# Gated linear attention: decays moved to the front of the chunk, C and G updated beside the output, straight-line code, and 20 f16 filler matmuls a chunk

## The chip, the cores and the metric

The kernel runs on one core of a Trainium2 chip. The metric is the device time of one execution in microseconds; lower is better. Before the change three executions took 9569.42, 9572.56 and 9575.33 us, the median being 9572.56 us.

## The reference

A decoder of four layers works on 1024 tokens of width 128. Twelve sub-blocks follow one another, each with a residual and a layer norm. The change touches the first one only, a gated linear attention with 16 heads of width 64:

```python
def step(carry, inp):
    S_K, C_QV, G = carry
    q_t, k_t, v_t, aK_t, aC_t = inp
    gate_outer = aK_t[..., :, None] * aK_t[..., None, :]
    S_K_gated = gate_outer * S_K
    C_QV_prev = aC_t[..., None] * C_QV
    k_t_C = jnp.einsum('bhk,bhkv->bhv', k_t, C_QV_prev)
    G = aK_t[..., None] * G + k_t[..., :, None] * k_t_C[..., None, :]
    S_K = S_K_gated + k_t[..., :, None] * k_t[..., None, :]
    C_QV = C_QV_prev + q_t[..., :, None] * v_t[..., None, :]
    S_C = jnp.einsum('bhij,bhjv->bhiv', S_K, C_QV)
    o_t = jnp.einsum('bhk,bhkv->bhv', q_t, S_C - G)
    return ((S_K, C_QV, G), o_t)
...
x = _layernorm(x + _L0_attn_ref(x, ...), axis=-1)
```

The gates aK and aC are sigmoids of projections of x. Three states per head (S_K, C_QV, G) are carried from token to token.

## The kernel before

`l0_attn` does the recurrence in 16 chunks of 64 tokens (`NCH` = 16, `CH` = 64). Two heads share a row of 128 partitions, so there are `PR` = 8 pairs. The states live in SBUF as `St`, `C` and `G` (128 x 1024, f32; only the two diagonal 64-blocks of each pair are used). All matmuls of this part are f32. `ps` is the whole of PSUM, eight banks.

Each engine has its own program, written out by hand, and the engines wait for one another through counting semaphores (`Event`, named in the code and below). A chunk runs like this, with lines of before:

- TensorE waits for `done` (all of the last chunk's state updates), projects q and k (L3580, 16 matmuls), then v (L3583).
- VectorE copies the gates at the chunk's last token to `end` (L3760) and makes eight scaled copies `pr` of q and k (L3763). TensorE transposes three of them (L3593) and makes two sets of scores (L3599). VectorE masks them (L3766), and TensorE waits for the second mask, `b1`.
- TensorE runs a long middle: L3612 to L3627 (inner products with `C`, the values and `St`), the gate projections of the next chunk (L3567), the second scores, the output products with `C` and `G` (L3640, L3641), L3646 and L3648, and the three outer products that update the states (L3657, event `up_full`).
- When the output products are there (`o_full`), ScalarE copies them to `oT` (L3715), and GpSimd (POOL) multiplies the three states by their decays: `Sd` from `St` (L3556), and `C` and `G` in place (L3557, L3558).
- Beside this, VectorE and ScalarE make the gates of the next chunk: z (L3740), a log-sigmoid on ScalarE (L3690 to L3694), then on VectorE L3746, a running sum (L3748), two differences `dm` and `de` (L3752, L3753) and a clamp (L3755), and last the powers on ScalarE (L3699).
- TensorE projects the output (L3663). VectorE adds it to the residual (`y`, L3791), then adds the outer products to `C` and `G` (L3800). TensorE transposes `Sd` (L3669) after `y`, VectorE scales the result (L3803) and adds the last outer product (L3807), and signals `done`.

The first 15 chunks run in one hardware loop (`Fori`) on each engine, the 16th as straight code. `chain` is a semaphore on which VectorE waits for its own results.

Of the kernel before, what the change touches and what calls it, by code (L numbers as in the profile page):

```python
# [15 lines left out]
ALU = mybir.AluOpType  # L16
# [4 lines left out]
F16 = mybir.dt.float16  # L21
# [3 lines left out]
P = 128  # L25
# [9 lines left out]
BANK = 512  # L35
# [3445 lines left out]
def l0_attn(env, t):  # L3481
# [12 lines left out]
    nc, CH, PR, DH = env.nc, 64, 8, 64  # L3494
    NCH = S // CH
    QA, KA, QS, KE, KEC, QI, KS, QE = range(8)
    TOKEN_BANKS = (2, 6, 4)
    MID, INV, START, END = range(4)
    with Phase(env, "l0a") as ph:
# [10 lines left out]
        ex = ph.sb("ex", [P, 4, 2, PR, CH])  # L3510
# [6 lines left out]
        oT = ph.sb("oT", [P, PR, CH])  # L3517
        St, Sd, C, G = (ph.sb(x, [P, PR, P]) for x in ("St", "Sd", "C", "G"))
        upto, before = ph.sb("upto", [CH, CH]), ph.sb("before", [CH, CH])
        one = ph.sb("one", [P, 1])  # L3520
        end = ph.sb("end", [P, 2, PR])
        dT = ph.sb("dT", [P, S])
        ps = ph.ps("ps", [P, 8, BANK])
        n = norm_buffers(ph, ps[:, 4:6, :])
        loaded, const, made, vec, x_full, held = (ph.sem(x) for x in ("loaded", "const", "made", "vec", "x_full", "held"))
        e = {k: Event(ph, k, m) for k, m in dict(
            xc=1, proj=2, z=2, ez=1, lnz=1, d=2, ex=4, prod=8, v=1, tr=3, tc=3, pt_full=1, pt=1, b1_full=1, b1=1,
            kc_full=1, kc=1, u_full=1, ue=2, b2_full=1, b2=1, o_full=1, o=1, y_full=1, y=1, up_full=3, decay=3,
            st_full=1, exz=1, zproj=1, done=1).items()}
        with nc.Block() as block:  # L3530
# [7 lines left out]
            @block.gpsimd  # L3538
            def _(eng):
                for s in (St, C, G):  # L3540
                    eng.memset(s[:, :, :], 0.0).then_inc(const, 1)
                eng.memset(one[:, :], 1.0).then_inc(const, 1)
                for m in (upto, before):
                    eng.memset(m[:, :], 1.0).then_inc(made, 1)
                eng.memset(reset[:, :, :], 1.0).then_inc(made, 1)
                eng.wait_ge(made, 3)
                eng.memset(reset[:, :, 0:1], 0.0).then_inc(const, 1)
                for m, base in ((upto, 0), (before, -1)):
                    eng.affine_select(out=m[:, :], in_=m[:, :], compare_op=ALU.is_ge, fill=0.0, base=base,
                                      pattern=[[1, CH]], channel_multiplier=-1).then_inc(const, 1)  # L3550
                eng.wait_ge(const, 7)
                with eng.Fori(0, NCH) as c:

                    e["o_full"].wait(eng, c)
                    decay = lambda g: end[:, g, :].unsqueeze(2).to_broadcast([P, PR, P])
                    e["decay"].by(eng.tensor_tensor(Sd[:, :, :], St[:, :, :], decay(0), ALU.mult))  # L3556
                    e["decay"].by(eng.tensor_tensor(C[:, :, :], C[:, :, :], decay(1), ALU.mult))  # L3557
                    e["decay"].by(eng.tensor_tensor(G[:, :, :], G[:, :, :], decay(0), ALU.mult))  # L3558

            @block.tensor  # L3560
            def _(eng):

                def gate_projections(c):
# [5 lines left out]
                    e["zproj"].by(mm)  # L3569

                def chunk(c, last=False):
                    wide = lambda b: ps[:, b:b + 2, :].rearrange("p a (q e) -> p (a q) e", e=P)
# [91 lines left out]
                    e["y_full"].by(mm)  # L3664

                    e["y"].wait(eng, c)
                    e["decay"].wait(eng, c)
                    for p in range(PR):
                        mm = eng.transpose(wide(0)[:, p, :], Sd[:, p, :], env.ident[:, :])  # L3669
                    e["st_full"].by(mm)  # L3670

                eng.wait_ge(loaded, 48)
                eng.wait_ge(const, 7)
                gate_projections(0)
                with eng.Fori(0, NCH - 1) as c:
                    chunk(c)
# [8 lines left out]
            def _(eng):  # L3685
# [32 lines left out]

                eng.wait_ge(const, 7)
                log_gates(0)  # L3720
                powers(0)
                with eng.Fori(0, NCH - 1) as c:
                    chunk(c)
# [4 lines left out]
            def _(eng):  # L3728
                chain = Chain(eng, vec)
# [27 lines left out]
                def chunk(c, last=False):  # L3757
                    e["proj"].wait(eng, c, 1)
                    e["ex"].wait(eng, c)
                    chain.did(eng.tensor_copy(end[:, :, :], ex[:, START, :, :, CH - 1]))  # L3760
                    for k, src, kind, g in ((KA, 1, INV, 0), (KE, 1, END, 0), (QE, 0, END, 1), (QA, 0, MID, 0),
# [25 lines left out]
                    if not last:  # L3787
                        gates(c + 1)
                        logarithms(c + 1)
                    e["y_full"].wait(eng, c)  # L3790
                    e["y"].by(eng.tensor_tensor(dT[:, bass.ds(c * CH, CH)], ps[:, 1, 0:CH], env.XT[:, bass.ds(c * CH, CH)],  # L3791
                                                ALU.add))

                    wide = lambda b: ps[:, b:b + 2, :].rearrange("p a (q e) -> p (a q) e", e=P)
                    blocks = [slice(0, 64), slice(64, 128)]
                    e["decay"].wait(eng, c)
                    e["up_full"].wait(eng, c)
                    for s, bank in ((C, 4), (G, 6)):
                        for r in blocks:
                            chain.did(eng.tensor_tensor(s[r, :, r], s[r, :, r], wide(bank)[r, :, r], ALU.add))  # L3800
                    e["st_full"].wait(eng, c)
                    for r in blocks:
                        chain.did(eng.tensor_tensor(St[r, :, r], wide(0)[r, :, r],  # L3803
                                                    end[r, 0, :].unsqueeze(2).to_broadcast([64, PR, 64]), ALU.mult))
                    chain.settle()
                    for r in blocks:
                        chain.did(eng.tensor_tensor(St[r, :, r], St[r, :, r], wide(2)[r, :, r], ALU.add))  # L3807
# [4 lines left out]
                eng.wait_ge(loaded, 48)  # L3812
                eng.wait_ge(const, 7)
# [4 lines left out]
                with eng.Fori(0, NCH - 1) as c:  # L3818
                    chain.enter(c, 15)
                    chunk(c)  # L3820
                chain.leave(NCH - 1)
                chunk(NCH - 1, last=True)
# [291 lines left out]
```

## Time and profile before

| what | value |
|---|---|
| median of three executions | 9572.56 us |
| the profiled execution's own time | 9572.16 us |
| its span, first to last instruction | 9570.3 us |
| mean granted TensorE clock | 0.875 |
| TensorE busy | 7952.3 us (83%) |
| VectorE busy | 6425.7 us (67%) |
| ScalarE busy | 3579.4 us (37%) |
| GpSimd busy | 2797.6 us (29%) |

The profiled execution took 1.9 us more than its span and lies 0.4 us under the median. "Granted clock" is the share of TensorE's full rate: 1.00 is 2.4 GHz and 0.50 is 1.2 GHz. The busy shares are those of twelve sub-blocks with different limits; what a change in the first is worth has to be read in its own stretch, which ends some 12% into the span.

### The profile page before, as it was taken

Reading aid. Unit: us, or ns where it says so; the run is one execution under the profiler, and the core shown is the slowest. Engines: PE = TensorE matmul, PEld = TensorE weight load, DVE = VectorE, ACT = ScalarE, POOL = GpSimd, SP = SyncE. Lnnn points to the kernel's source line nnn. Section 1 sums busy time; section 2 is a strip of 40 time slices with the busy share of each in tenths; the row PEclk is TensorE's granted clock in tenths of the full one; section 3 lists DMA queues with packets and bytes.
Section 4 is the critical chain, followed back from the end, with each engine's and each line's share of the span. In section 5 each row is a group of like instructions: output and inputs, shape, how many; then the busy total and the mean of one; then the engine's idle time right before and its main releaser. Section 6 shows DMA issues by size and latency. Waiting matters only on the chain. (4 is left out here: it accounts for less than half of the span.)

```text
span 9570.3 us, 115092 instructions
## 1 busy us (share of the span) xinstructions
PE 7952.3 (83%) x39237; PEld 3543.8 (37%) x39237; DVE 6425.7 (67%) x9792; ACT 3579.4 (37%) x5993; POOL 2797.6 (29%) x2353
## 2 busy tenths in 40 slices
PE   7999799999778889999788799999999975577744
PEld 6887622222142233333322233333333322122343
DVE  4444478878535577777466677777777764888754
ACT  2222257767423334444233244444444432022321
POOL 1010100000000056667200266666666653000000
PEclk7555689999799999999899999999999988688856
DMA  0000000000000000000000000000000000000000
GB/s 28 0 0 0 7 12 8 8 7 6 29 1 1 3 1 2 3 1 1 14 1 0 3 2 2 2 2 2 2 2 2 2 5 5 1 1 0 1 2 10
DMA packets 27683, 42.51 MB, mean 4 GB/s; under 512 B 8139, under 2 KB 22227, under 8 KB 26484
## 3 DMA queue, kind: packets, MB, share of 16 engines
q1 hardware_dynamic: 27238, 36.99, 1.5%
q8 instruction: 229, 3.75, 0.2%
q14 instruction: 216, 1.77, 0.1%
HBM read 28.02 MB, written 0.52 MB: 3 GB/s over the span
## 5 line engine op out<-in xcount | busy, mean ns | idle before, releaser
L984 POOL TENSOR_TENSOR l2x_acc<-l2x_acc,l2x_PR 128x512 f32<-128x512 f32 (+1 forms) x1184 | 1607.1, 1381 | 702.2 <-ACT l2x_PR L1177 700.4
L1177 ACT ACTIVATE l2x_PR<-l2x_ring_b 128x512 f32<-128x512 f32 x1632 | 919.3, 598 | 1265.5 <-PE l2x_ring_b L1079 1257.5
L1252 DVE TENSOR_REDUCE l2x_mx<-l2x_ring_a 128x1 f32<-128x1024 f32 x768 | 910.5, 1215 | 278.2 <-PE l2x_ring_a L1043 268.4
L1654 DVE TENSOR_REDUCE l0xs_mx<-l0xs_ring_a 128x1 f32<-128x1024 f32 x768 | 904.7, 1219 | 243.4 <-PE l0xs_ring_a L1508 237.8
L1622 ACT ACTIVATE l0xs_PR<-l0xs_ring_b 128x512 f32<-128x512 f32 x1632 | 883.8, 601 | 441.9 <-PE l0xs_ring_b L1537 435.4
L984 POOL TENSOR_TENSOR l1x_acc<-l1x_acc,l1x_PR 128x512 f32<-128x512 f32 (+1 forms) x592 | 802.9, 1381 | 340.5 <-ACT l1x_PR L1177 339.6
L1090 PE MATMUL l2x_oacc<-l2x_PR,l2x_V 128*64 128x512 f32 x3264 | 784.5, 606 | 0.0
L1177 ACT ACTIVATE l1x_PR<-l1x_ring_b 128x512 f32<-128x512 f32 x816 | 458.0, 598 | 652.5 <-PE l1x_ring_b L1079 647.6
L1079 PE MATMUL l2x_ring_b<-l2x_qb,l2x_kb_ones 66*128 66x512 f16 x1632 | 623.8, 382 | 0.0
L1078 PE MATMUL l2x_ring_b<-l2x_qa,l2x_ka 128*128 128x512 f16 x1632 | 623.2, 382 | 0.4 <-ACT l2x_PR L1177 0.4
L1043 PE MATMUL l2x_ring_a<-l2x_ka,l2x_qa 128*128 128x512 f16 x1536 | 464.7, 384 | 137.4 <-DVE l2x_mx L1252 120.0
L2789 PE MATMUL l3s_oacc<-l3s_PR,l3s_V 128*128 128x512 f32 x816 | 463.8, 653 | 127.7 <-DVE l3s_PR L2968 127.7
L1252 DVE TENSOR_REDUCE l1x_mx<-l1x_ring_a 128x1 f32<-128x1024 f32 x384 | 454.7, 1215 | 136.6 <-PE l1x_ring_a L1043 132.1
L1537 PE MATMUL l0xs_ring_b<-l0xs_qa,l0xs_ka 26*128 26x512 f16 x1632 | 494.6, 391 | 30.7 <-ACT l0xs_PR L1622 25.7
L1904 POOL COPY l0f_w_s<-l0f_w_all 128x768 f32 x17 | 14.0, 822 | 1637.8 <-DMA l0f_w_all<-in_l0f_w 1396.4
L1325 DVE TENSOR_TENSOR l2x_acc<-l2x_acc,l2x_PR 128x512 f32<-128x512 f32 x352 | 448.2, 1273 | 43.0 <-ACT l2x_PR L1177 32.6
L1549 PE MATMUL l0xs_oacc<-l0xs_PR,l0xs_V 128*9 128x512 f32 x3264 | 459.3, 626 | 0.0
L2857 ACT ACTIVATE l3s_PR<-l3s_ring_b 128x512 f32<-128x512 f32 x408 | 243.4, 597 | 503.3 <-PE l3s_ring_b L2781 503.1
L1090 PE MATMUL l1x_oacc<-l1x_PR,l1x_V 128*64 128x512 f32 x1632 | 395.9, 611 | 0.0
L1090 PEld LDWEIGHTS l2x_oacc<-l2x_PR,l2x_V 128*64 128x64 f32 x3264 | 214.5, 137 | 441.8 <-issue 405.2
L2903 DVE MAX8 l3s_cand<-l3s_ring_a 128x8 f32<-128x128 f32 x1600 | 347.9, 281 | 19.6 <-PE l3s_ring_a L2761 16.2
L1503 PE MATMUL l0xs_ring_a<-l0xs_kh 128*128 128x512 f16 x768 | 309.3, 403 | 48.3 <-DVE l0xs_mx L1654 44.0
(799 smaller groups left out, 13942.1 us busy)
## 6 DMA issues: line engine op xcount, KB each, us to landing
l0f_w_all<-in_l0f_w SPq DMA_DIRECT2D x1, 6528.0 KB, 19.1
l1f_w_all<-in_l1f_w SPq DMA_DIRECT2D x1, 3072.0 KB, 10.0
l0a_wp<-in_l0a_w SPq DMA_DIRECT2D x1, 2560.0 KB, 8.3
l0xs_ka<-l0xs_kh SPq DMA_DIRECT2D x96, 26.0 KB
ctxT<-in_ctxT SPq DMA_DIRECT2D x1, 2448.0 KB, 15.6
l0xs_qa<-l0xs_qh SPq DMA_DIRECT2D x128, 16.0 KB
l0xs_qa<-l0xs_m_rows SPq DMA_DIRECT2D x128, 2.0 KB
l0xs_ka<-l0xs_kl SPq DMA_DIRECT2D x48, 26.0 KB
```

The source lines that it names most:

```text
L984: eng.tensor_tensor(to, to, pr, ALU.add).then_inc(summed, 1)
L1043: mm = eng.matmul(slot[:, c:c + BANK], qa[:, h % 2, t * P:(t + 1) * P], ka[:, h % 2, o + c:o + c + BANK], start=True, stop=True)
L1078: eng.matmul(slot, ka[:, h % 2, ks], qa[:, h % 2, qs], start=True, stop=False)
L1079: eng.matmul(slot, kb_ones[:, h % 2, ks], qb[:, h % 2, qs], start=False, stop=True).then_inc(s_full, 1)
L1090: eng.matmul(oacc[half, :], V[:, h % 3, i, :], PR[:, (u * nkt + i) % NP_, :], start=i < 2, stop=i >= nkt - 2).then_inc(p_free, 1)
L1177: eng.activation(PR[:, k % NP_, :], ring_b[:, k % RB, :], ACT.Exp, scale=scale).then_inc(e_ready, 1)
L1252: eng.tensor_reduce(m[:, tt, c:c + 1], slot[:, :], AX.X, ALU.max).then_inc(a_free, 1)
L1537: eng.matmul(ring_b[:, k % RB, :], ka[r, b, j * P:(j + 1) * P], qa[r, b, hf * BANK:(hf + 1) * BANK], start=True, stop=True).then_inc(s_ful ...
L1549: mm = eng.matmul(oacc[32 * g:32 * g + e, :], V[:, kt, (u // 2) * e:(u // 2 + 1) * e], PR[:, (u * NKT + i) % NP_, :], start=i < G, stop=i ...
L1622: eng.activation(PR[:, k % NP_, :], ring_b[:, k % RB, :], ACT.Exp, scale=scale).then_inc(e_ready, 1)
L1654: eng.tensor_reduce(to, slot[:, :], AX.X, ALU.max).then_inc(a_free, 1)
L2789: eng.matmul(oacc[:, hf, :], V[:, kt, :], PR[:, k % NB, :], start=(kt == 0), stop=(kt == KT - 1)).then_inc(p_free, 1)
```

## The change

- The decays no longer work in place: POOL writes `Cd`, `Gd` and `Sd`, in this order, and it does so as soon as the previous chunk is `done` and `end` is copied, that is at the front of the chunk.
- VectorE adds the outer products to `Cd` and `Gd`, giving the new `C` and `G`, before the output's `y`, and then signals `cg`.
- `done` is split. After the scaling of `St` (L3803 before) VectorE signals `st`, for which the next chunk's q and k projections wait; the transposes wait for `done`.
- The loops are written out: 16 chunks of straight code on each engine.
- `keep(n)` issues n matmuls that nobody reads: f16, 128 rows, 64 columns of weights, 512 columns moving, into the upper half of PSUM bank 7. There are 3 ahead of the first transposes, 2 ahead of the second, the third and the scores, 4 ahead of the wait for `b1`, 3 ahead of the wait for `y`, and 4 after the transposes of `Sd`: 20 a chunk.

```diff
-                with eng.Fori(0, NCH) as c:
-                    e["o_full"].wait(eng, c)
+                for c in range(NCH):
+                    e["done"].wait(eng, c)
+                    e["end"].wait(eng, c)
                     decay = lambda g: end[:, g, :].unsqueeze(2).to_broadcast([P, PR, P])
+                    e["decay"].by(eng.tensor_tensor(Cd[:, :, :], C[:, :, :], decay(1), ALU.mult))
+                    e["decay"].by(eng.tensor_tensor(Gd[:, :, :], G[:, :, :], decay(0), ALU.mult))
                     e["decay"].by(eng.tensor_tensor(Sd[:, :, :], St[:, :, :], decay(0), ALU.mult))
-                    e["decay"].by(eng.tensor_tensor(C[:, :, :], C[:, :, :], decay(1), ALU.mult))
-                    e["decay"].by(eng.tensor_tensor(G[:, :, :], G[:, :, :], decay(0), ALU.mult))
...
+                def keep(n):
+                    for _ in range(n):
+                        eng.matmul(ps[64:128, 7, :], keep16[:, 0:64], keep16[:, :], start=True, stop=True)
...
                     e["xc"].wait(eng, c)
-                    e["done"].wait(eng, c)
+                    if c > 0:
+                        e["st"].wait(eng, c - 1)
...
                     for i, k in enumerate((KA, KE, QE)):
+                        keep(3 if i == 0 else 2)
                         e["prod"].wait(eng, c, i + 1)
+                        if i == 0:
+                            e["done"].wait(eng, c)
...
+                    keep(2)
                     e["prod"].wait(eng, c)
...
+                    keep(4)
                     e["b1"].wait(eng, c)
...
+                    e["cg"].wait(eng, c)
+                    keep(3)
                     e["y"].wait(eng, c)
...
                     e["st_full"].by(mm)
+                    keep(4)
```

POOL's program for a chunk, before (the body of its loop) and after (one of 16 copies); `l0a_` is the prefix of this sub-block:

```order
L3556 TENSOR_TENSOR l0a_Sd<-l0a_St,l0a_end 128x1024 [waits l0a_o_full]
L3557 TENSOR_TENSOR l0a_C<-l0a_C,l0a_end 128x1024
L3558 TENSOR_TENSOR l0a_G<-l0a_G,l0a_end 128x1024
L3552 REGISTER_ALU
L3552 COMPARE_AND_BRANCH
```

And POOL's program after, one chunk and the front of the next (L3559 to L3561 are the decays):

```order
L3559 TENSOR_TENSOR l0a_Cd<-l0a_C,l0a_end 128x1024 [waits l0a_end,l0a_done]
L3560 TENSOR_TENSOR l0a_Gd<-l0a_G,l0a_end 128x1024
L3561 TENSOR_TENSOR l0a_Sd<-l0a_St,l0a_end 128x1024
L3559 TENSOR_TENSOR l0a_Cd<-l0a_C,l0a_end 128x1024 [waits l0a_end,l0a_done]
L3560 TENSOR_TENSOR l0a_Gd<-l0a_G,l0a_end 128x1024
```

The three multiplications have moved from the output products to the front of the chunk, and write to other buffers.

VectorE's program from the running sum to the end of the chunk, before:

```order
L3752 TENSOR_TENSOR l0a_dm<-l0a_cum 128x1024 [waits l0a_vec]
L3753 TENSOR_TENSOR l0a_de<-l0a_cum 128x1024
L50 REGISTER_ALU
L3755 TENSOR_SCALAR l0a_dm<-l0a_dm 128x1024 [waits l0a_vec]
L3791 ISA [waits l0a_y_full]
L3791 TENSOR_TENSOR l0a_dT<-l0a_ps,XT 128x64
L3478 ISA
L3800 TENSOR_TENSOR l0a_C<-l0a_C,l0a_ps 64x8x64 [waits l0a_up_full,l0a_decay]
L3800 TENSOR_TENSOR l0a_C<-l0a_C,l0a_ps 64x8x64
L3800 TENSOR_TENSOR l0a_G<-l0a_G,l0a_ps 64x8x64 x2
L3803 TENSOR_TENSOR l0a_St<-l0a_ps,l0a_end 64x8x64 [waits l0a_st_full]
L3803 TENSOR_TENSOR l0a_St<-l0a_ps,l0a_end 64x8x64
```

And after (L3814 is the update of `C` and `G`, L3818 the residual, L3822 the scaling of `St`):

```order
L3769 TENSOR_TENSOR l0a_dm<-l0a_cum 128x1024 [waits l0a_vec]
L3770 TENSOR_TENSOR l0a_de<-l0a_cum 128x1024
L3772 TENSOR_SCALAR l0a_dm<-l0a_dm 128x1024 [waits l0a_vec]
L3814 TENSOR_TENSOR l0a_C<-l0a_Cd,l0a_ps 64x8x64 [waits l0a_up_full,l0a_decay,l0a_end]
L3814 TENSOR_TENSOR l0a_C<-l0a_Cd,l0a_ps 64x8x64
L3814 TENSOR_TENSOR l0a_G<-l0a_Gd,l0a_ps 64x8x64 x2
L3818 TENSOR_TENSOR l0a_dT<-l0a_ps,XT 128x64 [waits l0a_vec,l0a_y_full]
L3822 TENSOR_TENSOR l0a_St<-l0a_ps,l0a_end 64x8x64 [waits l0a_st_full]
L3822 TENSOR_TENSOR l0a_St<-l0a_ps,l0a_end 64x8x64
```

The four updates now stand ahead of the residual, and TensorE's transposes of `Sd` are released after both.

TensorE's program at the end of a chunk and the front of the next, after (L3577 are the fillers, L3685 the transposes of `Sd`, L3589 and L3592 the projections, L3605 the transposes):

```order
L3677 MATMUL l0a_ps<-l0a_oT,l0a_wo 128x64 x7
L3577 MATMUL l0a_ps<-l0a_keep 64x512 [waits l0a_cg]
L3577 MATMUL l0a_ps<-l0a_keep 64x512 x2
L3685 MATMUL l0a_ps<-ident,l0a_Sd 128x128 [waits l0a_decay,l0a_y]
L3685 MATMUL l0a_ps<-ident,l0a_Sd 128x128 x7
L3577 MATMUL l0a_ps<-l0a_keep 64x512 x4
L3589 MATMUL l0a_ps<-l0a_xc,l0a_wp 128x64 [waits l0a_st,l0a_xc]
L3589 MATMUL l0a_ps<-l0a_xc,l0a_wp 128x64 x15
L3592 MATMUL l0a_ps<-l0a_wp,l0a_xc 64x512 x2
L3577 MATMUL l0a_ps<-l0a_keep 64x512 x3
L3605 MATMUL l0a_ps<-ident,l0a_pr 64x128 [waits l0a_prod,l0a_done]
```

Three fillers stand behind the wait for `cg`, so they can't start before `C` and `G` are updated; the next four stand behind the transposes and ahead of the wait for `st`.

## Rows read from the trace of the kernel before

**Rows 1.** The page: the granted TensorE clock in tenths, in 40 slices

```profile
PEclk7555689999799999999899999999999988688856
```

**Rows 2.** Windows, one chunk each (columns: stretch, length, busy by engine, clock, DMA)

```profile
107.36:161.04 53.68, 44.18 (x453) 38.02 (x453) 28.66 (x34) 15.08 (x15) 8.56 (x3) 0.82 0.00 0
...
878.50:950.23 71.73, 65.90 (x453) 57.88 (x453) 30.46 (x34) 15.19 (x15) 7.56 (x3) 0.55 0.00 0
950.23:1004.03 53.80, 44.30 (x453) 38.10 (x453) 28.67 (x34) 15.08 (x15) 8.57 (x3) 0.82 0.00 0
...
28.90:1136.20 1107.30, 992.11 (x7232) 868.72 (x7232) 476.68 (x543) 245.33 (x242) 122.07 (x48) 0.60 0.00 0
```

**Rows 3.** Windows inside a long chunk, same columns

```profile
600.11:601.62 1.51, 0.00 (x0) 0.00 (x0) 1.51 (x3) 0.00 (x0) 0.00 (x0) 1.00 0.00 0
...
602.50:646.14 43.64, 43.64 (x298) 39.82 (x297) 17.27 (x13) 9.67 (x10) 7.57 (x3) 0.50 0.00 0
646.14:650.26 4.12, 3.68 (x18) 3.49 (x17) 0.28 (x2) 1.66 (x2) 0.00 (x0) 0.50 0.00 0
...
656.10:663.16 7.06, 7.06 (x33) 6.94 (x34) 0.00 (x0) 0.00 (x0) 0.00 (x0) 0.50 0.00 0
...
667.35:671.83 4.48, 4.47 (x86) 4.13 (x84) 1.92 (x3) 3.30 (x4) 0.00 (x0) 1.00 0.00 0
```

**Rows 4.** Windows inside a short chunk, same columns

```profile
115.67:117.19 1.52, 0.00 (x1) 0.01 (x1) 1.52 (x3) 0.00 (x0) 0.00 (x0) 1.00 0.00 0
117.19:143.90 26.71, 26.71 (x320) 24.27 (x320) 11.69 (x12) 7.33 (x7) 7.40 (x3) 1.00 0.00 0
...
145.11:148.08 2.97, 0.00 (x1) 0.01 (x1) 2.97 (x5) 0.16 (x1) 0.00 (x0) 0.50 0.00 0
```

**Rows 5.** Timeline of short chunks, VectorE (start, length, engine, line, what)

```profile
107.56 4.87 DVE L3763 TENSOR_TENSOR l0a_pr<-l0a_ps,l0a_ex 128x512 f32<-128x512 f32 x8
...
137.87 1.60 DVE L3746 SCALAR_TENSOR_TENSOR l0a_z<-l0a_z,l0a_ez 128x1024 f32<-128x1024 f32 x1 [4.77 <-ACT l0a_ez L3694]
...
147.81 0.21 DVE L3791 TENSOR_TENSOR l0a_dT<-l0a_ps,XT 128x64 f32 x1
...
149.37 1.40 DVE L3800 TENSOR_TENSOR l0a_G<-l0a_G,l0a_ps 64x512 f32<-64x512 f32 x2
150.80 1.41 DVE L3803 TENSOR_TENSOR l0a_St<-l0a_ps,l0a_end 64x512 f32<-64x512 f32 x2
```

**Rows 6.** Timeline, VectorE, the same gate operations before the first chunk, POOL idle

```profile
43.28 1.23 DVE L3746 SCALAR_TENSOR_TENSOR l0a_z<-l0a_z,l0a_ez 128x1024 f32<-128x1024 f32 x1 [6.01 <-ACT l0a_ez L3694]
...
49.14 0.69 DVE L3755 TENSOR_SCALAR l0a_dm<-l0a_dm 128x1024 f32<-128x1024 f32 x1
```

**Rows 7.** Timeline of short chunks, TensorE

```profile
107.15 3.68 PE L3583 MATMUL l0a_ps<-l0a_wp,l0a_xc 128*64 128x512 f32 x4
110.76 2.90 PE L3593 MATMUL l0a_ps<-ident,l0a_pr 128*64 128x128 f32 x24
...
125.83 3.74 PE L3567 MATMUL l0a_ps<-l0a_xc,l0a_wp 128*128 128x64 f32 x32
...
148.08 1.97 PE L3669 MATMUL l0a_ps<-ident,l0a_Sd 128*128 128x128 f32 x8 [4.18 <-DVE l0a_dT L3791]
153.85 0.66 PE L3580 MATMUL l0a_ps<-l0a_xc,l0a_wp 128*128 128x64 f32 x2 [3.81 <-DVEq L3810]
```

**Rows 8.** Windows, TensorE alone: f16 matmuls of 512 columns back to back

```profile
3427.20:3430.60 3.40, 3.40 (x9) 0.50 0.00 0
3435.00:3438.40 3.40, 3.40 (x18) 1.00 0.00 0
```

**Rows 9.** Timeline: VectorE with one PSUM operand, and POOL at the same time

```profile
3478.53 1.23 DVE L1216 TENSOR_TENSOR l1x_ka<-l1x_ring_a,l1x_ka 64x1024 f16<-64x1024 f32 x1
...
3478.54 1.27 POOL L984 TENSOR_TENSOR l1x_acc<-l1x_acc,l1x_PR 128x512 f32<-128x512 f32 x1 [1.55 <-ACT l1x_PR L1177]
```

**Rows 10.** The DMA queues in the first loop turn, 53.79 to 107.36 us

```profile
q8 instruction: 4, 0.07, 0.6%
```

More of the change, by code:

```diff
@@ L3517, in l0_attn @@
         oT = ph.sb("oT", [P, PR, CH])
-        St, Sd, C, G = (ph.sb(x, [P, PR, P]) for x in ("St", "Sd", "C", "G"))
+        St, Sd, C, G, Cd, Gd = (ph.sb(x, [P, PR, P]) for x in ("St", "Sd", "C", "G", "Cd", "Gd"))
+        keep16 = ph.sb("keep16", [P, BANK], F16)
         upto, before = ph.sb("upto", [CH, CH]), ph.sb("before", [CH, CH])
@@ L3528, in l0_attn @@
             kc_full=1, kc=1, u_full=1, ue=2, b2_full=1, b2=1, o_full=1, o=1, y_full=1, y=1, up_full=3, decay=3,
-            st_full=1, exz=1, zproj=1, done=1).items()}
+            st_full=1, exz=1, zproj=1, end=1, cg=1, st=1, done=1).items()}
         with nc.Block() as block:
@@ L3542, in _ @@
                 eng.memset(one[:, :], 1.0).then_inc(const, 1)
+                eng.memset(keep16[:, :], 0.5).then_inc(const, 1)
                 for m in (upto, before):
@@ L3550, in _ @@
                                       pattern=[[1, CH]], channel_multiplier=-1).then_inc(const, 1)
-                eng.wait_ge(const, 7)
-                with eng.Fori(0, NCH) as c:
-                    e["o_full"].wait(eng, c)
+                eng.wait_ge(const, 8)
+                for c in range(NCH):
+                    e["done"].wait(eng, c)
+                    e["end"].wait(eng, c)
                     decay = lambda g: end[:, g, :].unsqueeze(2).to_broadcast([P, PR, P])
+                    e["decay"].by(eng.tensor_tensor(Cd[:, :, :], C[:, :, :], decay(1), ALU.mult))
+                    e["decay"].by(eng.tensor_tensor(Gd[:, :, :], G[:, :, :], decay(0), ALU.mult))
                     e["decay"].by(eng.tensor_tensor(Sd[:, :, :], St[:, :, :], decay(0), ALU.mult))
-                    e["decay"].by(eng.tensor_tensor(C[:, :, :], C[:, :, :], decay(1), ALU.mult))
-                    e["decay"].by(eng.tensor_tensor(G[:, :, :], G[:, :, :], decay(0), ALU.mult))
             @block.tensor
@@ L3670, in chunk @@
                     e["st_full"].by(mm)
+                    keep(4)
                 eng.wait_ge(loaded, 48)
-                eng.wait_ge(const, 7)
+                eng.wait_ge(const, 8)
                 gate_projections(0)
-                with eng.Fori(0, NCH - 1) as c:
+                for c in range(NCH - 1):
                     chunk(c)
@@ L3717, in chunk @@
                         powers(c + 1)
-                eng.wait_ge(const, 7)
+                eng.wait_ge(const, 8)
                 log_gates(0)
                 powers(0)
-                with eng.Fori(0, NCH - 1) as c:
+                for c in range(NCH - 1):
                     chunk(c)
@@ L3759, in chunk @@
                     e["ex"].wait(eng, c)
-                    chain.did(eng.tensor_copy(end[:, :, :], ex[:, START, :, :, CH - 1]))
+                    e["end"].by(eng.tensor_copy(end[:, :, :], ex[:, START, :, :, CH - 1]))
                     for k, src, kind, g in ((KA, 1, INV, 0), (KE, 1, END, 0), (QE, 0, END, 1), (QA, 0, MID, 0),
@@ L3789, in chunk @@
                         logarithms(c + 1)
+                    wide = lambda b: ps[:, b:b + 2, :].rearrange("p a (q e) -> p (a q) e", e=P)
+                    blocks = [slice(0, 64), slice(64, 128)]
+                    e["end"].wait(eng, c)
+                    e["decay"].wait(eng, c)
+                    e["up_full"].wait(eng, c)
+                    for s, sd, bank in ((C, Cd, 4), (G, Gd, 6)):
+                        for r in blocks:
+                            chain.did(eng.tensor_tensor(s[r, :, r], sd[r, :, r], wide(bank)[r, :, r], ALU.add))
+                    chain.settle()
+                    eng.sem_inc(e["cg"].sem, 1)
                     e["y_full"].wait(eng, c)
@@ L3792, in chunk @@
                                                 ALU.add))
[L3794 to L3800, printed above, removed]
                     e["st_full"].wait(eng, c)
@@ L3805, in chunk @@
                     chain.settle()
+                    eng.sem_inc(e["st"].sem, 1)
                     for r in blocks:
@@ L3812, in _ @@
                 eng.wait_ge(loaded, 48)
-                eng.wait_ge(const, 7)
+                eng.wait_ge(const, 8)
                 eng.sem_inc(e["done"].sem, 1)
@@ L3817, in _ @@
                 logarithms(0)
-                with eng.Fori(0, NCH - 1) as c:
-                    chain.enter(c, 15)
+                for c in range(NCH - 1):
                     chunk(c)
-                chain.leave(NCH - 1)
                 chunk(NCH - 1, last=True)
```

## The prediction

> **What bounds the kernel now.** I first read the page for TensorE's granted clock by slice. It is at full rate in most of the span but at 0.5 to 0.6 in slices 2 to 4, which is the changed sub-block [rows 1]. Windows of one chunk each then show two kinds: three of the 15 loop turns take 53.6 to 53.8 us with a mean clock of 0.82, and twelve take 71.7 to 71.8 us with 0.55; the whole part takes 1107.3 us at 0.60 [rows 2]. The work is the same (453 matmul records in either kind), so 18.06 us a chunk hang on the clock.
>
> The reader is then to look where it changes, inside a long chunk. TensorE waits 1.51 us for the second mask, b1, at clock 1.00. It starts the middle, and from 602.50 us on the clock is 0.50 for 43.64 us in which TensorE is busy all the time. It is still 0.50 in the q and k projections (7.06 us), and back at 1.00 in the transposes and scores, right behind the v projection [rows 3]. In a short chunk the same wait of 1.52 us is followed by a middle at 1.00 throughout, 26.71 us; the clock falls only in the idle time before the transposes of Sd, at about 145 us [rows 4]. The matmuls of the middle are narrow (64 or 128 columns moving, many on 64 rows): at 0.50 they do not bring the clock back, at 1.00 they keep it. What precedes a rise is the v projection with 512 columns moving on 128 rows [rows 7]. So the b1 wait decides by a little: passed three times in 15, lost twelve times.
>
> The second bound shows in a short chunk's end. TensorE ends the output projection at 143.90 us [rows 4] and waits 4.18 us for VectorE's residual [rows 7], which stands behind the gate operations (137.87 to 147.81 us) [rows 5].
>
> **The change, part by part, on a short chunk (53.68 us).**
>
> *Fillers.* Nine and eighteen f16 matmuls of 512 columns fit into 3.40 us at the two clocks, almost filling it, with starts 0.43 and 0.217 us apart [rows 8]. I take these for the fillers (theirs have 64 columns of weights, not 128; nothing in the rows prices that apart). Four stand in the b1 wait: 0.87 us at 1.00, inside 1.52 us [rows 4], so they cost nothing and leave 0.65 us idle. They are dense work in front of the very point at which the clock is lost. I expect the clock to be held there in nearly every chunk.
>
> *Front.* From v to the scores takes 3.61 + 2.83 = 6.44 us before, v at 0.50 and the 24 transposes nearly all at 1.00 [rows 7]. With v at 1.00 it is half of 3.61, 1.8 us; nine fillers add 1.95 us and the transposes stay 2.83 us, together 6.6 us: +0.2. Cover for them is the eight scaled copies on VectorE, 4.87 us from 107.56 us on [rows 5], so some of the fillers lie on the path; that is counted in the sum.
>
> *Decays first.* POOL's three operations leave the gate operations. Those take 9.94 us beside POOL (137.87 to 147.81) [rows 5] and 6.55 us without it (43.28 to 49.83) [rows 6]. They now end at 144.4 us. In their new place they run beside the scaled copies, which read one operand from PSUM: such an operation takes its usual 1.23 us with POOL active all along [rows 9], so I price the new place at 0. From the other side, had the eight copies been stretched as the gate operations were (by half), 4.87 us would grow by 2.4 us. The decays are due a whole chunk later, so their own length is covered.
>
> *C and G before y.* Each of the two updates takes 1.43 us (149.37 to 150.80) [rows 5]: 144.4 + 2.86 = 147.3 us, and some 0.1 us to the signal cg. The output projection covers none of this in a short chunk, as it ended at 143.90. The idle time is thus 3.5 us, the clock falls as before, and the three fillers behind cg run at 0.50: 1.28 us. Transposes of Sd 1.97 us [rows 7], scaling of St 1.41 us [rows 5] and some 0.25 us of signals give the next projection at 152.3 us, against 153.85: -1.6. The last addition to St (1.4 us) goes beside that projection; the four fillers (1.71 us at 0.50) end no later than the wait for st.
>
> *The projections at 1.00.* Three fillers, eight transposes and four fillers are about 4.9 us of dense work in one piece, longer than the 3.68 us of v that precede a rise. I expect the clock back by the start of the q and k projections: 7.06 us [rows 3] become 3.74 us, the same form at 1.00 [rows 7]: -3.3.
>
> *Straight code.* TensorE's instructions now come from memory in every chunk. In the first loop turn they did too (four packets on the instruction queue [rows 10]; later turns have none), and it took 53.57 us (53.79 to 107.36) against 53.68 [rows 2]. Price 0, bounds -0.2 and +0.5 us a chunk. The memset of the filler tile lies under the weight loads: 0.
>
> Chunk: 53.7 + 0.2 - 1.6 - 3.3 = 49.0 us. Fifteen of them are 735 us in place of 1022 (107.36 - 53.57 = 53.79 to 1075.77): -287. The last chunk (60.4 us, at 0.50 from its b1 wait on) gains the difference of the middles, 48.20 (601.62 to 646.14 + 3.68) [rows 3], less 26.71 [rows 4] less 3.3 for gate projections it hasn't got, and pays 1 us for fillers: -17. From the profiled 9572.2 us: 9268 us. I allow for one chunk in 15 that still loses the clock at b1 (next part: 18 us): 9286 us. The median of before is 0.4 us above the profiled execution, so this is also my number for the median.
>
> **A rule that speaks against it.** The rows show a clock of 0.50 beside a TensorE that was busy for all of 43.64 us [rows 3]. The Trainium skill (TensorE: Matmul & The Clock Gate, "What's actually happening") ties the clock to how busy the engine has recently been. By that rule a busy middle would be at 1.00 whatever stands in front, fillers in a wait of 1.5 us would decide nothing, and the time would be that of the third rival below. The trace disagrees: busy time alone did not bring it back, in twelve chunks.
>
> **Rivals.**
>
> *Lost in many chunks.* The fillers leave 0.65 us idle at b1, and the middle's matmuls are unchanged. A chunk that loses the clock there costs 71.74 - 3.3 (projections) - 1.35 (end: C and G are done at 649.1 us under the output projection, then 1.28 + 1.97 + 1.65 us to 654.75, against 656.10) + 0.2 = 67.3 us, 18 more than a held one. Half of them: 9268 + 7.5 x 18.3 = 9405 us; all: 9540. For it: twelve losses at the same place. Against: three were passed with 1.5 us wholly idle, so little was missing.
>
> *Held everywhere.* The clock doesn't fall in the last idle time either, or comes back among the first fillers: they and the Sd transposes take half, -1.6 us a chunk, 9244 us. Against it: 3.5 us idle, where a fall came after 1.2 us before [rows 4].
>
> *Fillers only cost (slower).* The clock pattern stays. A long chunk pays three fillers at 0.50 and six at 1.00 on the path at its front, 2.6 us, and gets 1.35 back at its end: +1.25, twelve times 15; the last chunk pays 3. If the moved front also costs the three short chunks their luck, 3 x 19 = 58 more: 9591 to 9648, I say 9600. It decides from the point at which no more than three chunks are short. For it: nothing in the rows shows a filler of this form holding a clock.
>
> **How the numbers follow.** Held in nearly all, 9286 us, own range 9255 to 9330: 0.68. Lost in many, 9405: 0.17. Held everywhere, 9244: 0.08. Fillers only cost, 9600: 0.07, of which 0.04 are slower by over 0.2% (19 us, about what the measurement tells from no change) and 0.03 within it. Faster is 0.68 + 0.17 + 0.08 = 0.93. Range 9240 to 9400: it takes in half of the first rival and most of the second.
>
> **What would show it.** Windows by chunk near 49 us with a clock over 0.85, fifteen alike; the middle at 1.00 and 26.7 us long; gate operations on VectorE of 6.6 us; POOL's decays beside the scaled copies, these still 4.87 us for eight; the next projection about 6 us behind the clamp, at 1.00 and 3.7 us long. I am wrong if chunks of 60 us and more are common (the clock), if the chunks are alike but over 51 us (fillers or copies on the path), or if TensorE pauses for code.

## The result and the profile after

Four executions of the changed kernel took 9264.32 to 9312.73 us, median 9286.47; the kernel before, beside them, 9572.69. The ratio is 0.9702, 95% interval 0.9675 to 0.9729. A second series with another profiled execution gave 9276.67 (five executions, 9261.33 to 9279.71) against 9563.43, ratio 0.9694 (0.9680 to 0.9707).

The page of the changed kernel: its span, and the granted clock in tenths, 40 slices, as in [rows 1].

```profile
span 9262.5 us, 115111 instructions
PEclk9998899997989999998999999999999977688856
```

Slices 2 to 4 went from 5, 5 and 5 to 9, 9 and 8 (the 6 of before is slice 5, in which its changed part ended). Next the windows, with the columns of [rows 2] (stretch, length, busy time of PE, PEld, DVE, ACT and POOL, clock, DMA): the changed part, all behind it, one chunk, and the last chunk.

```profile
29.50:843.22 813.72, 737.65 (x7552) 596.37 (x7552) 404.71 (x543) 246.96 (x242) 89.74 (x48) 0.92 0.01 1
843.22:9262.50 8419.28, 6940.31 (x31973) 2668.31 (x32005) 5952.88 (x9248) 3334.93 (x5751) 2672.46 (x2289) 0.91 0.02 4
544.07:592.88 48.81, 44.76 (x474) 36.05 (x476) 25.29 (x34) 15.27 (x15) 5.61 (x3) 0.93 0.01 1
788.44:843.22 54.78, 49.68 (x408) 40.78 (x408) 17.61 (x26) 6.95 (x7) 5.61 (x3) 0.72 0.00 1
```

The part took 1107.30 us at 0.60 [rows 2] and takes 813.72 at 0.92: -293.6 us. Its 15 turns (the name from here on for the first 15 chunks, the former loop turns) are alike, 48.5 to 49.7 us, 734.0 in all; none has a low clock in its middle. What lies behind took 8434.1 us before (9570.3 - 1136.20) and takes 8419.3 here, and none of it was changed; below it turns out to be the difference of one execution to another.

Inside the chunk of 48.81 us, windows with the same columns, which answer to [rows 3, 4]: scores, b1 wait, middle, wait for cg, three fillers, transposes of Sd, four fillers with the wait for st, projections of q and k.

```profile
550.46:552.54 2.08, 2.08 (x66) 2.01 (x66) 0.88 (x1) 0.57 (x1) 0.00 (x0) 1.00 0.00 0
552.47:554.06 1.59, 1.05 (x9) 0.36 (x5) 1.59 (x3) 0.00 (x0) 0.00 (x0) 1.00 0.04 10
554.06:580.77 26.71, 26.71 (x320) 24.27 (x320) 11.79 (x14) 7.33 (x7) 0.00 (x0) 1.00 0.01 2
580.77:584.05 3.28, 0.00 (x0) 0.00 (x1) 3.08 (x5) 2.82 (x3) 0.00 (x0) 0.60 0.00 0
584.05:585.47 1.42, 1.42 (x4) 0.36 (x4) 0.23 (x1) 1.07 (x2) 0.00 (x0) 0.50 0.02 6
585.47:587.37 1.90, 1.90 (x10) 1.57 (x9) 0.00 (x0) 0.00 (x0) 0.00 (x0) 0.50 0.00 0
587.37:589.09 1.72, 1.49 (x6) 0.54 (x5) 1.43 (x3) 0.00 (x0) 0.00 (x0) 0.73 0.00 0
589.09:592.78 3.69, 3.69 (x33) 3.62 (x33) 1.32 (x2) 0.00 (x0) 0.00 (x0) 1.00 0.00 0
```

The middle stays at 1.00 behind a wait that the fillers leave 0.54 us idle. The clock falls in the 3.28 us without work and is back among the four fillers, so the projections run at full rate. (In every third turn it comes back a little later: in the one before this, the projections took 3.99 us.)

VectorE in the same stretch (start, length, engine, line, what, then idle before), which answers to [rows 5]; and POOL's decays in their new place:

```profile
544.28 4.88 DVE L3780 TENSOR_TENSOR l0a_pr<-l0a_ps,l0a_ex 128x512 f32<-128x512 f32 x8
...
574.64 1.23 DVE L3763 SCALAR_TENSOR_TENSOR l0a_z<-l0a_z,l0a_ez 128x1024 f32<-128x1024 f32 x1 [4.67 <-ACT l0a_ez L3711]
...
580.51 0.69 DVE L3772 TENSOR_SCALAR l0a_dm<-l0a_dm 128x1024 f32<-128x1024 f32 x1
581.11 1.39 DVE L3814 TENSOR_TENSOR l0a_C<-l0a_Cd,l0a_ps 64x512 f32<-64x512 f32 x2
582.54 1.40 DVE L3814 TENSOR_TENSOR l0a_G<-l0a_Gd,l0a_ps 64x512 f32<-64x512 f32 x2
584.47 0.23 DVE L3818 TENSOR_TENSOR l0a_dT<-l0a_ps,XT 128x64 f32<-128x64 f32 x1 [0.53 <-DVE l0a_G L3814]
```

```profile
544.39 1.90 POOL L3559 TENSOR_TENSOR l0a_Cd<-l0a_C,l0a_end 128x1024 f32<-128x1024 f32 x1 [43.21 <-DVE l0a_end L3777]
...
548.11 1.90 POOL L3561 TENSOR_TENSOR l0a_Sd<-l0a_St,l0a_end 128x1024 f32<-128x1024 f32 x1
```

The gate operations last 6.55 us (574.64 to 581.19), the eight copies 4.88 us with POOL beside them.

### The profile page after: what moved, and what is told of

It reads as the page before. It is cut to its first block and busy times, and to the rows that moved or that the text cites. A ratio compares the mean times of both kernels' runs of the same rounds, so it can differ in the third digit from the quotient of the medians.

```text
span 9262.5 us, 115111 instructions
## 1 busy us (share of the span) xinstructions
PE 7678.0 (83%) x39525; PEld 3264.7 (35%) x39557; DVE 6357.8 (69%) x9792; ACT 3581.9 (39%) x5993; POOL 2767.7 (30%) x2354
```

## Experiments

A lost turn is one whose middle ran at 0.50. "After" is the changed kernel. The last three columns are read from one profiled execution of each kernel. The ratios are to the kernel before in the same series (medians 9572.7, 9569.3, 9573.1 and 9563.4 us in the four series); that of the lean kernel with the held end leaves out its slowest execution, 9380.6 us.

| kernel | median us (range) | ratio (95%) | changed part, profiled | turns kept | lost of 15 |
|---|---|---|---|---|---|
| before | 9572.7 (9569.4-9575.3) | 1 | 1107.3 | 53.6 to 53.8 | 12 |
| after | 9286.5 (9264.3-9312.7) | 0.9702 (.9675-.9729) | 813.7 | 48.5 to 49.7 | 0 |
| no fillers | 9364.8 (9354.3-9375.8) | 0.9787 (.9757-.9817) | 897.4 | 50.6 to 51.3 | 3 |
| fillers alone | 9376.9 (9361.1-9403.9) | 0.9801 (.9766-.9836) | 909.2 | 54.6 to 56.3 | 0 |
| only b1 fillers | 9308.7 (9294.4-9316.0) | 0.9727 (.9698-.9756) | 843.9 | 50.1 to 51.6 | 0 |
| all but b1 | 9462.7 (9437.7-9468.2) | 0.9887 (.9858-.9916) | 991.2 | 48.3 to 48.8 | 10 |
| half-row fillers | 9590.7 (9569.8-9623.8) | 1.0020 (1.0005-1.0034) | 1143.4 | 52.8 | 14 |
| decays late | 9330.7 (9316.7-9341.2) | 0.9745 (.9728-.9761) | 882.3 | 52.2 to 54.4 | 1 |
| held end | 9330.2 (9308.5-9347.9) | 0.9745 (.9724-.9766) | 881.5 | 47.3 to 50.2 | 4 |
| held end, lean | 9279.7 (9222.0-9380.6) | 0.9676 (.9635-.9717) | 936.7 | 45.7 | 8 |
| lean, seven | 9224.2 (9218.7-9235.7) | 0.9647 (.9634-.9660) | 775.8 | 45.7 to 47.4 | 0 |
| after, seven at b1 | 9267.4 (9263.3-9275.7) | 0.9689 (.9676-.9702) | 814.6 | 48.7 to 50.3 | 0 |
| held end, seven | 9252.6 (9237.1-9267.1) | 0.9670 (.9656-.9683) | 795.8 | 47.3 to 49.5 | 0 |
| after, again | 9276.7 (9261.3-9279.7) | 0.9694 (.9680-.9707) | 814.8 | 48.7 to 50.4 | 0 |

### The order of the work without the fillers

```diff
-                        keep(3 if i == 0 else 2)
-                    keep(2)
-                    keep(4)
-                    keep(3)
-                    keep(4)
```

> The changed kernel without any of its 20 fillers: the new order, decays first, straight code. If the fillers hold the clock (my theory), most chunks lose it at the b1 wait again: a lost chunk then costs 71.74 us less 2.2 us at its end (C and G under the output projection), 69.5; a kept one 53.68 - 2.2 = 51.4; twelve and three of them make 988 us in place of 1022, so 9540 us. If order and straight code were what paid (rival), it stays at 9290 us or goes a little below, as 2 us a chunk of fillers are gone from the path.

Measured: 9364.8 us, far under the 9540 expected, so the working behind that number was wrong. Windows of a kept and of a lost turn, and of the middle of the lost one:

```profile
104.85:155.70 50.85, 44.03 (x453) 37.98 (x454) 25.29 (x34) 15.06 (x15) 5.61 (x3) 0.84 0.00 1
257.76:327.17 69.41, 65.88 (x453) 57.90 (x454) 25.38 (x34) 15.19 (x15) 5.61 (x3) 0.55 0.00 1
...
267.85:310.00 42.15, 42.15 (x294) 38.30 (x295) 12.21 (x14) 11.34 (x11) 0.00 (x0) 0.51 0.01 1
```

The new order with its written-out loops is worth 2.8 us in a kept turn (53.68 to 50.85). But the gain, 210 us, is five times 15 of these: only three turns were lost in place of twelve. The b1 wait is as long and as empty as before; TensorE's timeline of the lost turn shows it:

```profile
267.85 0.43 PE L3623 MATMUL l0a_ps<-l0a_C,l0a_pr 128*64 128x128 f32 x2 [1.52 <-DVE l0a_b L3778]
...
268.58 0.66 PE L3623 MATMUL l0a_ps<-l0a_C,l0a_pr 128*64 128x128 f32 x2
```

So what stands in the wait does not decide alone. The runs below point to the moment at which the wait falls, which any edit that shortens a turn moves. The working had this only as the luck of the three short chunks.

### The fillers without the new order

The kernel before, loops and all, with 16 of the fillers (the four behind the Sd transposes have no place there):

```diff
+                        keep(3 if i == 0 else 2)
+                    keep(2)
+                    keep(4)
+                    keep(3, 0)
```

> The kernel before (loops, old order, decays late) with 16 of the 20 fillers: 3, 2, 2, 2 at the front, 4 ahead of the b1 wait, 3 ahead of the wait for y into bank 0. The last four have no free half bank in the old order and are left out. My theory: the middle is held at 1.00 in nearly all chunks, 53.7 + 0.2 us each, or 50.6 where the clock is back for the projections: 9290 to 9345 us. Rival (order and straight code pay): 9572 us plus 2 to 3 us a chunk of fillers, 9600 to 9620.

Measured: 9376.9 us, no turn lost. That the middle would be held was right, but the time lies above the 9290 to 9345 us expected: each turn pays 1.0 to 2.6 us (54.6 to 56.3 in place of 53.68 us), where 0.2 had been counted. Twelve turns get 18 us back. The two halves save 204 and 192 us (against 9569.3 in their series) and together 286: they rescue mostly the same turns.

### Only the b1 fillers, and all but these

```diff
# only b1: every keep(...) goes but
                     keep(4)
                     e["b1"].wait(eng, c)
# all but b1:
-                    keep(4)
                     e["b1"].wait(eng, c)
```

> The changed kernel with only the four fillers ahead of the b1 wait. My theory: that is the one place at which the clock is lost for a whole middle, so the middle is held (26.7 us), but the projections after the end run at 0.50: 51.4 us a chunk, 2.4 more than the 49 with all fillers, about 9320 us. If the b1 place is not the one that decides, it is near the kernel without fillers, 9500 and more.

> The changed kernel without the four fillers ahead of the b1 wait, the other 16 kept. My theory: many chunks are lost at b1 (67 us in place of 49); at twelve in 15 as before, 9268 + 12 x 18.3 = 9490 us, and between 9400 and 9540. If the other 16 do the work, 9286 us.

Measured: 9308.7 and 9462.7 us. Four matmuls a chunk, 0.87 us of work, are worth 176 us beside the other sixteen (9462.7 - 9286.5); by themselves they do 154 us better than the sixteen by themselves. Without them ten turns of 15 are lost, more than with no fillers at all. Windows of a kept turn and of the next one, and how both leave the b1 wait (timeline):

```profile
121.89:170.35 48.46, 43.40 (x470) 35.55 (x472) 25.30 (x35) 15.28 (x15) 5.61 (x3) 0.96 0.01 1
170.35:236.17 65.82, 63.64 (x470) 54.63 (x472) 25.38 (x35) 15.39 (x15) 5.61 (x3) 0.64 0.00 1
```

```profile
131.88 0.43 PE L3625 MATMUL l0a_ps<-l0a_C,l0a_pr 128*64 128x128 f32 x2 [1.52 <-DVE l0a_b L3782]
...
180.33 0.43 PE L3625 MATMUL l0a_ps<-l0a_C,l0a_pr 128*64 128x128 f32 x2 [1.51 <-DVE l0a_b L3782]
```

The same wait, the same work behind it, and ahead of it the same work at 1.00 for 14 us (projections, fillers, transposes, scores): one turn keeps the clock and the next loses it. The order of kept and lost repeats through the part (one kept, two lost), so this is no noise. What differs is when the wait falls, and further back how the last turn ended; that the moment decides is an inference from this.

The other sixteen fillers, from "only b1" to after, bring 30 us (843.9 to 813.7): 2 us a turn, the q and k projections at full rate less what the fillers take.

### Fillers on half of the rows

```diff
-                        eng.matmul(ps[64:128, 7, :], keep16[:, 0:64], keep16[:, :], start=True, stop=True)
+                        eng.matmul(ps[64:128, 7, :], keep16[0:64, 0:64], keep16[0:64, :], start=True, stop=True)
```

> The changed kernel with all 20 fillers on 64 of the 128 rows: the same number, length and places, half of the array at work. If it is enough that TensorE isn't idle (rival), the time stays at 9286 us. If the clock follows the work in the array (my theory), the fillers count about half, and some chunks are lost at b1 or keep 0.50 in the projections: 9330 to 9450 us.

Measured: 9590.7 us, 0.2% slower than before and well outside the 9330 to 9450 us expected: these fillers do not count half, nothing is left of the gain. Windows: the b1 wait and what comes behind it in the second turn, and the whole turn:

```profile
117.34:119.00 1.66, 0.81 (x10) 0.21 (x4) 1.66 (x3) 0.00 (x0) 0.00 (x0) 1.00 0.00 0
119.00:160.00 41.00, 41.00 (x292) 37.52 (x293) 12.22 (x14) 11.33 (x11) 0.00 (x0) 0.52 0.00 1
...
107.05:178.75 71.70, 70.84 (x473) 58.82 (x474) 25.39 (x34) 15.40 (x15) 5.61 (x3) 0.57 0.00 1
```

Fourteen turns are lost with them, none with full rows. The b1 wait does not settle why: one of its four fillers started while the scores still ran (at 117.10 us), so the wait was 0.85 us idle and not 0.54. The end of a lost turn does. There TensorE is never idle ahead of the q and k projections, and three fillers and eight transposes stand in front of the rows below. Windows of the four fillers and of the projections, on half of the rows in the turn above:

```profile
169.79:171.63 1.84, 1.84 (x6) 0.53 (x5) 1.55 (x3) 0.00 (x0) 0.00 (x0) 0.50 0.00 0
171.63:178.65 7.02, 7.02 (x34) 6.90 (x33) 1.20 (x2) 0.00 (x0) 0.00 (x0) 0.50 0.01 2
```

and on full rows, in the lost turn of "all but b1" shown before:

```profile
230.65:232.37 1.72, 1.05 (x5) 0.38 (x5) 1.42 (x3) 0.00 (x0) 0.00 (x0) 1.00 0.00 0
232.37:236.06 3.69, 3.69 (x32) 3.62 (x33) 1.32 (x2) 0.00 (x0) 0.00 (x0) 1.00 0.00 0
```

Both had over 9 us of unbroken work at 0.50 behind them. Three fillers, eight transposes and four fillers on full rows brought the clock back, the same ones on half of the rows did not, and the projections took 7.02 us in place of 3.69. What differs is how much of the array the fillers put to work; in both the engine was busy all the time until the clock was back or the projections began. The Trainium skill (TensorE: Matmul & The Clock Gate, "What's actually happening") speaks of how busy the engine has recently been; read as busy time, these rows contradict it, as the middles of before did.

### The decays in their old place

```diff
-                    e["done"].wait(eng, c)
-                    e["end"].wait(eng, c)
+                    e["o_full"].wait(eng, c)
```

> The changed kernel with POOL's three decays back behind the output products, beside the gate operations. The gate operations take 9.9 us beside POOL and 6.55 without: +3.4 us a chunk on the path to cg, 16 chunks: 9286 + 51 = 9337 us, if the clock does not change. If POOL's neighbourhood doesn't matter, 9286 us.

Measured: 9330.7 us, 44 more than after; the part is 68.6 us longer in the profiled execution (whose 9341.2 us is the slowest of the four), of which one lost turn is 17 and the rest 3.7 us in each of the other 14. Beside POOL the gate operations take 10.11 us in this run (454.68 to 464.79) against 6.55 in after, 3.6 us more, so nearly all that the new place of the decays gains comes from there.

### Holding the clock at the end of the chunk

Thirteen fillers fill the idle time before cg. In the lean form those at the front and behind cg are left out.

```diff
+                    for _ in range(13):
+                        eng.matmul(ps[64:128, 0, :], keep16[:, 0:64], keep16[:, :], start=True, stop=True)
                     e["cg"].wait(eng, c)
```

> The changed kernel with 13 more fillers ahead of the wait for cg, into bank 0, whose products ScalarE has copied by then: 13 x 0.217 = 2.8 us in the 3.3 us idle there. If the clock is then held through the end, three fillers and the eight transposes run at 1.00: 1.42 + 1.90 us become 0.65 + 1.0, -1.6 us a chunk, about 9286 - 25 = 9261 us. If the fall comes anyway, no change; if the fillers end late, plus up to 0.5 us a chunk.

> The same 13 fillers ahead of cg, the 4 ahead of b1 and the 4 behind the transposes, but none at the front (9) and not the 3 behind cg. The front is then bound by VectorE's eight copies, 5.2 us from the end of the k projection to the scores in place of 6.4: -1.25 us a chunk, with the held end 9286 - 25 - 19 = 9242 us. If the front fillers are needed for the clock, chunks are lost and it is over 9300 us.

Measured: 9330.2 and 9279.7 us, where 9261 and 9242 were expected. The end is held: kept turns take 47.28 and 45.69 us with not a moment at 0.50 (but for the first two of the first kernel, 50.2 and 49.5 us). But from the ninth turn on every second one is lost in the first kernel, and every second one from the start in the lean one (windows of the first kernel, a kept and a lost turn, then of the lost one's b1 wait and middle; behind these two of the lean kernel):

```profile
389.94:437.22 47.28, 45.72 (x487) 36.41 (x489) 25.29 (x35) 15.27 (x15) 5.61 (x3) 1.00 0.01 2
437.22:505.95 68.73, 67.53 (x487) 56.09 (x489) 25.38 (x34) 15.38 (x15) 5.61 (x3) 0.65 0.00 1
...
445.61:447.20 1.59, 1.05 (x8) 0.36 (x5) 1.59 (x3) 0.00 (x0) 0.00 (x0) 1.00 0.00 0
447.20:449.89 2.69, 2.69 (x22) 1.80 (x23) 0.05 (x1) 0.00 (x0) 0.00 (x0) 1.00 0.00 0
449.89:495.00 45.11, 45.11 (x303) 41.89 (x304) 15.13 (x18) 11.33 (x11) 0.00 (x0) 0.50 0.00 1
```

```profile
121.77:167.46 45.69, 43.09 (x474) 35.81 (x475) 25.29 (x34) 15.06 (x15) 5.61 (x3) 1.00 0.01 1
167.46:234.39 66.93, 65.07 (x474) 55.35 (x475) 25.38 (x34) 15.16 (x15) 5.61 (x3) 0.64 0.00 1
```

The loss is at b1 again, where four fillers leave 0.54 us idle, and shows only 2.69 us into the dense but narrow middle. In the first kernel six turns of 47.3 us in a row were kept before the first one was lost, so it is not the turn's own work that decides. The gain at the end was real and was given back at b1, most likely because the turns had become shorter and the wait came at other moments. The lean kernel's profiled execution was its slowest; its others, down to 9222.0 us, must have lost fewer turns. (Only the profile of one is at hand, so that is inferred.)

### Seven fillers in the b1 wait

```diff
-                    keep(4)
+                    keep(7)
                     e["b1"].wait(eng, c)
```

This edit on the lean kernel, on after, and on the kernel with the held end, together with after once more:

> The changed kernel with 13 fillers between the output projection and the wait for cg, seven (not four) in the b1 wait, four behind the transposes of Sd, and none at the front nor behind cg. With four in the b1 wait every second chunk was lost there (45.7 and 66.9 us in turn). Theory: what is idle of that wait (0.65 us with four fillers, about nothing with seven: 7 x 0.217 = 1.52 us) is what loses the clock. Then every chunk takes 45.7 to 45.9 us with no time at 0.50, the stage some 762 us (814 - 15 x 3.1 - 5), the kernel about 9215 us. Rival: the clock is lost at another place of the chunk or at the same one in spite of the fillers; then long chunks of 66 us stay, the time is 9280 us or more and spreads by 50 us and more.

> The changed kernel with seven fillers in the b1 wait in place of four. 3 x 0.217 = 0.65 us more of them fit into what the wait leaves idle, so a chunk grows by 0.1 us at most. Theory (the 48 us spread of the changed kernel's runs is single chunks lost at b1): 9264 to 9290 us, all 15 chunks at 48.5 to 49.8 us, spread under 20 us. Rival (the spread comes from the stages behind, or losses have nothing to do with what is idle): median as the changed kernel's, 9286, and the same spread of some 50 us.

> The changed kernel with the 13 fillers between output projection and the wait for cg and seven in the b1 wait. With four there, chunks of 47.3 us without any low clock stood beside four lost ones of 68.7 us, at b1. Theory (the idle rest of the b1 wait decides): all 15 chunks 47.3 us, stage about 787 us, kernel about 9240 us. Rival: lost chunks stay, 9300 us or more.

> The changed kernel once more, unchanged, for a second profiled execution and the spread of its runs (9264 to 9313 so far). Theory (single chunks lost in the stage make the spread): the 15 turns differ from 734.0 us by what the execution differs from 9264, in steps of 18 to 21 us. Rival: the 15 turns take 734 us again (within 2 us) and the difference lies in the stages behind.

Measured: 9224.2, 9267.4, 9252.6 and 9276.7 us, and no turn lost in any of the four. Lost turns went from eight to none and from four to none by three matmuls in one wait, without a longer wait or longer kept turns (45.7 and 47.3 us as before), so what these turns' b1 wait had left idle is what lost the clock. In two of the kernels with seven, the profiled execution is the slowest of the five, and in the lean one the slowest is 12 us above it, less than one lost turn costs (21 us); so most likely none was lost in the others either. The lean kernel with seven, a usual turn, one with some low clock, and the b1 wait (windows), and its b1 wait and end (timeline):

```profile
240.39:286.09 45.70, 43.63 (x477) 36.16 (x478) 25.30 (x35) 15.06 (x15) 5.61 (x3) 1.00 0.01 1
564.13:611.33 47.20, 45.80 (x477) 36.73 (x478) 25.28 (x35) 15.08 (x15) 5.61 (x3) 0.95 0.00 1
...
247.63:249.21 1.58, 1.58 (x11) 0.69 (x8) 1.58 (x3) 0.00 (x0) 0.00 (x0) 1.00 0.00 0
```

```profile
247.63 1.70 PE L3577 MATMUL l0a_ps<-l0a_keep 128*64 128x512 f16 x7
249.21 0.43 PE L3624 MATMUL l0a_ps<-l0a_C,l0a_pr 128*64 128x128 f32 x2
...
275.85 2.99 PE L3679 MATMUL l0a_ps<-l0a_keep 128*64 128x512 f16 x13
279.58 1.06 PE L3684 MATMUL l0a_ps<-ident,l0a_Sd 128*128 128x128 f32 x8 [0.74 <-DVEq L3815]
```

The seven fill the wait and the middle starts no later. It is the fastest kernel of this study: 52 us under after in the same series, with 17 us between its executions. It missed the 9215 us expected: seven turns of 15 still had 1.9 to 5.7 us at low clock, at their ends and fronts and not in the middle, and took 46.4 to 47.4 us. That is 9 us; the last chunk, of which 5 us of gain had been expected, took 56.8 us, 2 more than in after. So the part is 775.8 us and not 762. The kernel with the held end missed its 787 us too (795.8). After with seven has the part of after once more (814.6 and 814.8 us): there were no lost turns to rescue, and its 9 us less lie in the rest.

After once more decides where the time of its executions varies. Windows of the changed part and of what is behind it:

```profile
29.70:844.40 814.70, 739.26 (x7552) 596.74 (x7552) 404.61 (x543) 246.98 (x242) 89.77 (x48) 0.92 0.01 1
844.40:9278.00 8433.60, 6954.75 (x31973) 2673.81 (x32005) 5948.85 (x9249) 3335.49 (x5751) 2671.59 (x2289) 0.91 0.02 4
```

The part takes 1.0 us more than in the first execution, the unchanged rest 14.3 us more, most of it in the attention of layers 1 and 2. The theory that single lost turns make the spread falls for these two executions; the one of 9312.73 us has no profile, and stays open.

## Why the prediction came out as it did

- **The b1 wait held in nearly every chunk: right.** Four fillers lay inside the wait, the middle took 26.71 us at 1.00, in all 15 turns alike, and without these fillers ten turns are lost. "Nearly" was put down as one lost turn, 18 us: none was lost in either profiled execution.
- **How safe that is: missed.** I took the fillers in the wait for what decides. The order alone already cut the lost turns from twelve to three, and with four fillers in the wait eight turns were lost once the turns had become 3 us shorter. That after loses none is thus partly luck: its wait is left 0.54 us idle, as theirs was.
- **Front: right.** From v to the scores 6.49 us (543.97 to 550.46), 6.6 predicted.
- **Decays first: right.** Gate operations 6.55 us, the copies 4.88 us with POOL beside them (4.87 before [rows 5]); the run with late decays puts 3.7 us a turn on it (3.4 predicted).
- **C and G before y: right.** Idle 3.28 us (3.5 predicted), fillers 1.42 (1.28), transposes 1.90 (1.97). The next projection starts 7.90 us behind the clamp's end. The sum had 7.9; "about 6 us" in the list of what would show it was a slip against that sum.
- **The projections at 1.00: right.** 3.69 us, 3.74 predicted (3.99 in every third turn).
- **Straight code: within its bounds.** DMA share in a turn is 0.01. The order alone saves 2.8 us in a kept turn where the terms without fillers give 1.6 + 1.28 = 2.9, which leaves about nothing for code. No run had the loops and the new order both, so the two are not told apart.
- **Turn and turns.** 48.8 us against 49.0; the 15 turns -288.0 us against -287.
- **The last chunk: wrong.** Predicted -17 us, measured 60.43 to 54.78, -5.65. Its timeline, TensorE, in the changed kernel:

```profile
805.23 2.00 PE L3641 MATMUL l0a_ps<-l0a_pr,l0a_St 128*128 128x64 f32 x16
810.11 1.97 PE L3611 MATMUL l0a_ps<-l0a_ue,l0a_pr 64*64 64x64 f32 x32 [2.88 <-issue]
```

and the window of the same kernel behind that wait, up to the end of the output projection:

```profile
810.11:836.83 26.72, 26.72 (x193) 26.03 (x193) 4.46 (x6) 1.88 (x2) 0.00 (x0) 0.50 0.00 1
```

The last chunk has no gate projections. I took their 3.3 us out of the middle, but they had stood in a wait: TensorE is now idle for 2.88 us in front of the second scores. The granted clock is 1.00 up to the end of this wait and 0.50 from there on, so the rest takes 26.72 us, as it did before. Half of that, 13 us, is by estimate the gain that did not come. The wait stood in the trace of before (a timeline row, then the window behind it), hidden since the clock was low there already:

```profile
1103.50 1.97 PE L3599 MATMUL l0a_ps<-l0a_ue,l0a_pr 64*64 64x64 f32 x32 [2.88 <-issue]
...
1103.50:1130.28 26.78, 26.78 (x192) 26.02 (x192) 1.72 (x2) 1.88 (x2) 5.60 (x3) 0.50 0.01 1
```

- **The sum.** -287 and -17 gave 9268 us, and the allowance 9286. Measured for the changed part is -293.6, from which 9572.2 us become 9278.6: the second profiled execution, whose rest is as long as before's, took 9279.7, and the second series has its median at 9276.7. The first profiled execution (9264.3) had 15 us of luck in the rest. That 9286 is so near the measured 9286.5 is luck in part: it rests on two errors of opposite sign, 11 us too much for the last chunk and 18 us for a lost turn that was not seen.

Where the 293.6 us come from: 2.83 us in 15 turns by the new order with written-out loops (42); nine turns rescued by the same (160; that its timing does it is inferred); the last chunk (7); three more turns by the b1 fillers (843.9 against 897.4: 54); the other fillers 30. That is 293, and the order in which the parts are added decides their shares: with fillers first, these rescue all twelve.

## What to carry to other kernels

Where the clock is the bound, look for the wait in front of narrow matmuls and fill all of it with full-row work whose result nobody reads; with a third of this one left idle, none, four or eight turns were lost by what had been edited elsewhere. Judge such an edit by how many turns are lost, turn by turn, and not by the mean. And when an operation drops out of one pass, look what wait it stood in.

## What the runs showed of the hardware

- Equal waits of 1.51 and 1.52 us, with equal work for 14 us ahead of them and behind them, keep the clock in one turn and lose it in the next, in a pattern that repeats. In longer idle time the fall came 0.7 us after its start (changed kernel, at 581.4 us), after 1.2 us [rows 4], or not before its end at 2.88 us (810.11 us). What the moment is counted against, no row shows.
- The fall can come late: 0.8 us (no fillers, wait ended at 267.85) to 2.69 us behind the end of the wait, in matmuls that follow one another without a gap. It must not be put down to the instructions at which it appears.
- Three f16 fillers of 512 columns, eight transposes and four fillers, in one piece behind over 9 us of work at 0.50, brought the clock back on 128 rows (1.00 from 230.65 us on) and not on 64 rows (0.50 up to 182.25 us).
- In the changed kernel too the clock came back among three fillers, eight transposes and four fillers, without a projection among them (0.50 at 585.47, 1.00 at 589.09 us).
- VectorE and POOL on operands in SBUF stretch each other: the gate operations take 6.55 us alone and 9.94 to 10.11 beside the three decays, and these take 1.90, 2.87 and 3.87 us (run with late decays). The eight copies with an operand in PSUM take 4.88 us beside the decays and 4.87 without, and the decays 1.90 us each.
